# Cross-attention: two heads in column halves of TensorE, and softmax sums by pairs on GpSimd and threes on TensorE

## The chip, the core and the metric

The kernel runs on one core of one Trainium2 chip. The metric is the device time of one execution in microseconds (us). Engines are named as in the profile: PE is TensorE (PEld its weight loads), DVE is VectorE, ACT is ScalarE, POOL is GpSimd, SP is SyncE. Each has its own queue and takes its instructions in the order in which they are written; between engines there are semaphores alone.

## What is computed

One decoder layer in float32: self-attention, cross-attention, feed-forward. The change touches the cross-attention, for 16 batch rows of 224 queries and 750 context rows:

```python
q = rmsnorm(latent @ wq.T reshaped to (B, 224, 16 heads, 64), q_norm_w)
k = rmsnorm(inputs @ wk.T reshaped to (B, 750, 4 heads, 64), k_norm_w)
v = inputs @ wv.T reshaped to (B, 750, 4 heads, 64)
scores = q @ k.T                      # four query heads share one key head
attn = softmax(scores) ; out = attn @ v ; x = x + out @ wo.T
```

## The kernel before

`cross_attention` is one program for all engines. It goes through 16 batch rows, the first and the last written out and the 14 between them in a loop, and each batch row through 8 units. A unit is two query heads of one key head, 2 x 224 = 448 columns. The context is cut into 6 tiles of 125 rows, so a batch row has 48 score tiles. Its steps, by their letter in `ORDER`:

- `m` `rough_scores` (L1250) on PE, then `maximum` (L1435) on DVE: four rough maxima for the next unit. There is one bank for them, so each waits for the last maximum.
- `x` `spread_max` (L1257) on PE and `shift` (L1440, L1442) on DVE: the four maxima are spread and made ready for the next unit's scores.
- `s` `scores` (L1267, L1268) on PE into one of two banks, then `exponent` (L1343) on ACT into `expo`, a ring of 4 tiles.
- `w` `weigh_values` (L1279) on PE: the product with the values, over the six tiles of the unit. Its stationary operand is 128 columns wide: 64 of `v` and 64 of ones (or the other way round for odd key heads), so half of the output rows are the weighted sum and the other half the sum of the exponentials. The operands are float32, and each product stands in the trace as two matmuls.
- `n` `quotients` on ACT (L1351, L1352: the reciprocal as a logarithm and an exponential; L1357 the high part) and on DVE (L1452, L1453, L1455, then L1460 the low part), all on 64 rows of 448.
- `p` places for pieces, listed by unit in `PIECES`: `kv` projection of keys and values of the next batch row (`project`), `km`, `kr`, `ks` their norm and scaling (L1398, L1402 and L95 to L97, L1412), `kt` and `qt` transposes of keys (L1220) and queries (L1231) with their high and low parts (L1421, L1428 the low ones), `wo` the output projection (`output`) and its residual (L1468). Keys, values and the output use the three products of `split_matmul` (L67 to L69). The pieces and the spread use two banks in turn.

In the order before, one weighing stands between two score steps, and 3 to 5 of a unit are taken in the next one. The exponent of tile 4 waits for the weighing of tile 0 of the same unit, as the ring has 4 places. The output projection of a batch row is two pieces of 24 matmuls, in units 0 and 1 of the next one. POOL makes the low part of the context (L1501) and the squares of the keys (L1507), and is idle else. SP issues the loads. `self_attention` is not touched; in it L486 and L489 put four heads of 32 columns side by side, by the output rows that each is given.

## Time and profile before

| what | us |
|---|---|
| median of 3 runs | 4003.81 |
| lowest and highest | 3997.95 and 4004.77 |
| the profiled execution | 4006.89 |
| its span | 4004.9 |
| mean granted PE clock | 0.934 |
| PE busy | 3359.7 (84%) |
| DVE busy | 2597.3 (65%) |
| ACT busy | 1959.2 (49%) |
| POOL busy | 552.8 (14%) |
| DMA packets of the hardware queue | 25.3% of 16 engines |

The span holds the self-attention, the query projection, the cross-attention (its first score starts at 1258.3 us, its last residual at 3034.2) and the feed-forward, one after the other. The share of a busy engine over the whole span is a mean over these; the change is in the stretch from 1258 to 3035. Starts are exact in it; the length of a matmul holds its way through the array, so the distance of two starts says what one costs. "Idle before" is the idle time of the engine right before the instructions of a group.

### The profile page before, as it was taken

Reading aid. Unit: us, or ns where it says so; the run is one execution under the profiler, and the core shown is the slowest. Engines: PE = TensorE matmul, PEld = TensorE weight load, DVE = VectorE, ACT = ScalarE, POOL = GpSimd, SP = SyncE. Lnnn points to the kernel's source line nnn. Section 1 sums busy time; section 2 is a strip of 40 time slices with the busy share of each in tenths; the row PEclk is TensorE's granted clock in tenths of the full one; section 3 lists DMA queues with packets and bytes.
Section 4 is the critical chain, followed back from the end, with each engine's and each line's share of the span. In section 5 each row is a group of like instructions: output and inputs, shape, how many; then the busy total and the mean of one; then the engine's idle time right before and its main releaser. Section 6 shows DMA issues by size and latency. Waiting matters only on the chain. (4 is left out here: it accounts for less than half of the span.)

```text
span 4004.9 us, 54718 instructions
## 1 busy us (share of the span) xinstructions
PE 3359.7 (84%) x15392; PEld 2435.4 (61%) x15392; DVE 2597.3 (65%) x4511; ACT 1959.2 (49%) x4273; POOL 552.8 (14%) x526
## 2 busy tenths in 40 slices
PE   3777778786967999999999999999992899992399
PEld 2555556564755666666666666666661688771287
DVE  5666666664754666666666666766675665777853
ACT  2544444454543445544444454544443333766763
POOL 1222222231331001101110000101100110000000
PEclk9899999997988999999999999999996899996699
DMA  1000000001332111111111111111104445788874
GB/s 56 24 15 28 28 28 28 14 24 55 121 121 63 34 41 31 41 35 43 35 43 41 38 36 33 41 33 43 37 15 162 148 152 174 256 277 320 295 259 157
DMA packets 289058, 342.87 MB, mean 86 GB/s; under 512 B 137760, under 2 KB 162336, under 8 KB 287776
## 3 DMA queue, kind: packets, MB, share of 16 engines
q1 hardware_dynamic: 284608, 320.40, 25.3%
q0 software_dynamic: 4320, 20.97, 1.3%
q8 instruction: 53, 0.87, 0.1%
q14 instruction: 77, 0.63, 0.1%
HBM read 228.04 MB, written 113.25 MB: 85 GB/s over the span
## 5 line engine op out<-in xcount | busy, mean ns | idle before, releaser
L1279 PE MATMUL b_pv<-b_expo,b_v 125*128 125x448 f32 x1536 | 697.1, 546 | 0.0
L1435 DVE TENSOR_REDUCE b_neg_max<-b_max 112x1 fp32r<-112x750 f32 x512 | 480.7, 939 | 325.8 <-PE b_max L1250 319.9
L1343 ACT ACTIVATE b_expo<-b_score 125x448 f32<-125x448 f32 x768 | 415.1, 540 | 543.4 <-PE b_score L1268 410.3
L1267 PE MATMUL b_score<-b_qs,b_k_high 128*125 128x448 f32 x768 | 455.2, 593 | 28.1 <-DVE b_q_max L1442 27.8
L1250 PE MATMUL b_max<-b_k_high,b_qs 128*112 128x512 f32 (+1 forms) x1024 | 294.0, 369 | 14.2 <-DVE b_neg_max L1435 14.1
L1279 PEld LDWEIGHTS b_pv<-b_expo,b_v 125*128 125x128 f32 x1536 | 260.0, 192 | 64.1 <-issue 29.0
L1268 PE MATMUL b_score<-b_q_max,b_k_low 68*125 68x448 f32 x768 | 285.2, 371 | 0.0
L67 PE MATMUL d_prod<-f_wd_high,f_d_ot_high 128*128 128x512 f32 x336 | 132.8, 395 | 140.4 <-DVE f_d_ot_low L2334 140.3
L543 ACT ACTIVATE a_prob<-a_prob,a_neg_max 112x112 f32<-112x112 f32 (+1 forms) x512 | 215.3, 424 | 48.3 <-DVE a_inv_total L659 47.3
L1267 PEld LDWEIGHTS b_score<-b_qs,b_k_high 128*125 128x125 f32 x768 | 144.8, 189 | 149.4 <-issue 115.6
L709 POOL TENSOR_TENSOR a_prob<-a_prob,a_inv_total 112x448 f32<-112x448 f32 (+1 forms) x128 | 164.6, 1306 | 478.4 <-DVE a_inv_total L659 478.4
L1250 PEld LDWEIGHTS b_max<-b_k_high,b_qs 128*112 128x112 f32 x1024 | 168.5, 180 | 93.3 <-DVE b_neg_max L1435 47.1
L67 PE MATMUL b_piece<-b_wkv_high,b_cpair_high 128*125 128x512 f32 x384 | 183.9, 479 | 40.8 <-POOL b_cpair_low L1501 38.5
L1268 PEld LDWEIGHTS b_score<-b_q_max,b_k_low 68*125 68x125 f32 x768 | 146.6, 191 | 86.7 <-issue 84.5
L1501 POOL TENSOR_TENSOR b_cpair_low<-b_craw,b_cpair_high 128x500 fp32r<-128x500 f32 x96 | 121.8, 1275 | 547.5 <-ACT b_cpair_high L1307 546.6
L1507 POOL TENSOR_TENSOR b_square<-b_kv 125x256 f32<-125x256 f32 x96 | 60.0, 625 | 989.2 <-ACT b_kv L1314 989.2
L531 ACT ACTIVATE a_qt_high<-a_shared 128x224 fp32r<-128x224 f32 x64 | 22.9, 357 | 339.4 <-PE a_shared L437 339.4
L1918 ACT ACTIVATE f_g_out<-g_prod 128x512 f32<-128x512 f32 x168 | 99.9, 594 | 175.4 <-PE g_prod L69 174.3
L67 PE MATMUL a_shared<-a_wqkv_high,a_xnt_high 128*112 128x512 f32 x384 | 177.1, 461 | 5.5 <-DVE a_kpad_low L631 2.7
L68 PE MATMUL a_shared<-a_wqkv_high,a_xnt_low 128*112 128x512 f32 x384 | 166.1, 432 | 0.0
L69 PE MATMUL a_shared<-a_wqkv_low,a_xnt_high 128*112 128x512 f32 x384 | 164.3, 428 | 0.0
L1314 ACT ACTIVATE b_kv<-b_piece 125x512 f32<-125x512 f32 x96 | 57.4, 597 | 215.4 <-PE b_piece L69 215.4
(296 smaller groups left out, 8325.1 us busy)
## 6 DMA issues: line engine op xcount, KB each, us to landing
b_q<-qn SPq DMA_DIRECT2D x512, 56.0 KB, 2.0
b_craw<-in_ctx_t_dram SPq DMA_DIRECT2D x96, 250.0 KB, 2.7
gate<-f_g_out SPq DMA_DIRECT2D x84, 256.0 KB, 2.0
f_g_in<-gate SPq DMA_DIRECT2D x42, 512.0 KB, 3.9
up<-f_g_out SPq DMA_DIRECT2D x84, 256.0 KB, 2.3
f_o_u<-up SPq DMA_DIRECT2D x42, 512.0 KB, 9.1
f_d_p<-gated SPq DMA_DIRECT2D x72, 256.0 KB, 4.3
f_d_u<-up SPq DMA_DIRECT2D x72, 256.0 KB, 4.7
```

What stands on the lines that cost most here:

```text
L67: pe.matmul(out, sh, mh, start=start, stop=False)
L68: pe.matmul(out, sl, mh, start=False, stop=False)
L69: return pe.matmul(out, sh, ml, start=False, stop=stop)
L543: act.activation(prob[g][:, h, c], prob[g][:, h, c], ACT.Exp, bias=neg_max[:, q, h:h + 1], scale=SCALE, accum_out=total[:, q, h:h + 1]).th ...
L709: pool.tensor_tensor(pr[:, :, c0:c1], pr[:, :, c0:c1], inv_total[:, q, :, None].broadcast_to([TQ, GH, c1 - c0]), ALU.mult).then_inc(prob_d ...
L1250: m = pe.matmul(max_bank[0:TQ, c0:c1], qs[:, h, q * TQ:(q + 1) * TQ], k_high[:, j, c0:c1], start=True, stop=True)
L1267: pe.matmul(bank, k_high[:, j, cols], qs[:, 2 * u:2 * u + 2, :].rearrange("p h t -> p (h t)"), start=True, stop=False)
L1268: pe.matmul(bank, k_low[:, j, cols], q_max[u % 2][:, :, :].rearrange("p h t -> p (h t)"), start=False, stop=True).then_inc(score_done, 1)
L1279: pe.matmul(pv_bank[u % 2][:, 0:2 * SEQ], v[:, t, j // 2, pair_, :].rearrange("p a d -> p (a d)"), expo[place(u, t)][:, :], start=t == 0, ...
L1343: act.activation(expo[place(u, t)][:, :], score_bank[t % 2][0:CW, 0:2 * SEQ], ACT.Exp).then_inc(exp_done, 1)
L1435: dve.tensor_reduce(neg_max[:, s:s + 1], max_bank[0:TQ, 0:CTX], AX.X, ALU.max, negate=True).then_inc(max_done, 1)
L1501: pool.tensor_tensor(cpair[n % 2][1][:, :, :], craw[n % 2][:, :, :], bits(cpair[n % 2][0][:, :, :]), ALU.subtract).then_inc(c_low, 1)
```

## The change

The values are no longer paired with ones: `v` holds 64 columns for each key head. `weigh_values` makes one product per head, 64 columns and 224 moving columns, head 0 to the output rows 0 to 63 and head 1 to 64 to 127, in the left half of the bank. POOL adds the exponential tiles in pairs (0 and 1, 2 and 3, 4 and 5) into `summed`, and a new PE step `z`, `add_up`, multiplies the three sums with ones into the right half of the same bank, again by head in row halves. The quotients then work on 128 rows of 224. The ring has 8 places. The high and low parts of a unit's output (`l`) are taken two units later, the output projection is cut into four pieces of 12 matmuls (a half of the heads by a half of the queries), the second adding to `xout`. Root and scaling of the keys, splitting of the values, the loads and all orders move, and DVE has an order of its own. The weights of the output are laid out to fit.

```diff
-        RING = 4
+        RING = 8
...
-        v = sb("v", [CW, CT, 2, 3, XD])
+        v = sb("v", [CW, CT, KVH, XD])
+        ones = sb("ones", [CW, XD])
...
+        summed = [[sb(f"summed{i}_{j}", [CW, 2 * SEQ]) for j in range(3)] for i in range(2)]
...
-        PIECES = [[("kt", 3), ("kt", 4), None, None, ("kt", 5), ("wo", 0)],
...
+        PIECES = [[("kt", 3), ("kt", 4), ("kt", 5), ("sv", 1), ("kv", 0), None],
...
-        ORDER = ("m0 s0 p0 w3 s1 m1 p1 w4 s2 m2 w5 n0 p2 "
-                 "s3 m3 n1 w0 p3 s4 x s5 w1 n2 p4 w2 p5").split()
+        ORDER = ("m0 a2 s0 l0 p0 s1 m1 w3 w4 w5 p1 m2 s2 a0 p2 s3 z0 m3 n0 s4 a1 p3 s5 x "
+                 "p4 w0 w1 w2 p5").split()
+        DVE_ORDER = "m0 l0 m1 p0 m2 p1 m3 p2 x n0 p3 p4 p5".split()
...
+        def output_step(n):
+
+            return (1, n, 2 + n) if n < 2 else (0, n - 2, n - 2)
+
+        def summed_to(b, u, t):
+
+            return at(b, 3 * U, 3 * u + t // 2 + 1)
...
+                half, q, i = output_step(n)
+                pe.wait_ge(attn_low, at(b, U, 4 * half + 4))
+                bank = take_bank(("wo", n), wo_read, at(b, 4, i + 1))
+                for k in range(4 * half, 4 * half + 4):
...
-                pair_ = slice(0, 2) if j % 2 == 0 else slice(1, 3)
-                pe.matmul(pv_bank[u % 2][:, 0:2 * SEQ], v[:, t, j // 2, pair_, :].rearrange("p a d -> p (a d)"),
-                          expo[place(u, t)][:, :], start=t == 0, stop=t == CT - 1).then_inc(ring_used, 1)
...
+                for h in range(2):
+                    m = pe.matmul(pv_bank[u % 2][h * XD:(h + 1) * XD, 0:SEQ], v[:, t, j, :],
+                                  expo[place(u, t)][:, h * SEQ:(h + 1) * SEQ], start=t == 0, stop=t == CT - 1)
+                m.then_inc(ring_used, 1)
+
+            def add_up(b, u, _):
+
+                pe.wait_ge(summed_done, summed_to(b, u, CT - 1))
+                for i in range(3):
+                    for h in range(2):
+                        m = pe.matmul(pv_bank[u % 2][h * XD:(h + 1) * XD, SEQ:2 * SEQ], ones[:, :],
+                                      summed[u % 2][i][:, h * SEQ:(h + 1) * SEQ], start=i == 0, stop=i == 2)
+                m.then_inc(total_done, 1)
...
-                wait(act, ring_used, at(b, 48, i - 3))
+                if not (isinstance(b, int) and b == 0 and i < RING):
+                    act.wait_ge(ring_used, at(b, 48, i - RING + 1))
+                    act.wait_ge(summed_done, summed_to(b, (i - RING) // CT, (i - RING) % CT))
...
+            def reciprocals(b, u, _):
+                act.wait_ge(total_done, at(b, U, u + 1))
...
+                own.done(act.activation(recip[:, :], pv_bank[u % 2][:, SEQ:2 * SEQ], ACT.Ln))
...
+            def add_exponentials(b, u, t):
+
+                pool.wait_ge(exp_done, at(b, 48, 6 * u + 2 * t + 2))
+                if t == 0:
+                    wait(pool, total_done, at(b, U, u - 1))
+                pool.tensor_tensor(summed[u % 2][t][:, :], expo[place(u, 2 * t)][:, :], expo[place(u, 2 * t + 1)][:, :],
+                                   ALU.add).then_inc(summed_done, 1)
```

How the orders move is seen at two places. First PE, in unit 6 of the first batch row, from the first weighing that was left over from unit 5. Before, one weighing (`b_pv`) stands between score steps (`b_score`), maxima (`b_max`) and a key transpose (`b_kn`):

```order
L1279 MATMUL b_pv<-b_expo,b_v 128x448
L1267 MATMUL b_score<-b_qs,b_k_high 125x448
L1268 MATMUL b_score<-b_q_max,b_k_low 125x448
L1250 MATMUL b_max<-b_k_high,b_qs 112x512
L1250 MATMUL b_max<-b_k_high,b_qs 112x238
L1220 MATMUL b_piece<-ident,b_kn 128x125 x4
L1279 MATMUL b_pv<-b_expo,b_v 128x448
L1267 MATMUL b_score<-b_qs,b_k_high 125x448
L1268 MATMUL b_score<-b_q_max,b_k_low 125x448
L1250 MATMUL b_max<-b_k_high,b_qs 112x512
L1250 MATMUL b_max<-b_k_high,b_qs 112x238
```

And after the change, from the same weighings (L1286 for L1279, L1257 for L1250, L1274 and L1275 for L1267 and L1268, L1226 for L1220; the new `add_up` is L1295):

```order
L1286 MATMUL b_pv<-b_expo,b_v 64x224 x6
L1226 MATMUL b_piece<-ident,b_kn 128x125 x4
L1257 MATMUL b_max<-b_k_high,b_qs 112x512
L1257 MATMUL b_max<-b_k_high,b_qs 112x238
L1274 MATMUL b_score<-b_qs,b_k_high 125x448
L1275 MATMUL b_score<-b_q_max,b_k_low 125x448
L1226 MATMUL b_piece<-ident,b_kn 128x125 x4
L1274 MATMUL b_score<-b_qs,b_k_high 125x448
L1275 MATMUL b_score<-b_q_max,b_k_low 125x448
L1295 MATMUL b_pv<-b_summed_0,b_ones 64x224 x2
L1295 MATMUL b_pv<-b_summed_1,b_ones 64x224 x2
L1295 MATMUL b_pv<-b_summed_2,b_ones 64x224 x2
```

The three left-over weighings stand together, the scores follow one another, and the sums of the unit before stand between the fourth score and the last maximum.

Second DVE, in unit 5, where the keys of the next batch row are scaled (`b_kn`). Before:

```order
L1435 TENSOR_REDUCE b_neg_max<-b_max 112x1
L1412 TENSOR_TENSOR b_kn<-b_kv,b_k_root 125x512 x2
L1435 TENSOR_REDUCE b_neg_max<-b_max 112x1
L1452 TENSOR_TENSOR b_excess<-b_pv,b_recip 64x448
L1453 SCALAR_TENSOR_TENSOR b_excess<-b_excess,b_recip 64x448
L1455 SCALAR_TENSOR_TENSOR b_attn<-b_excess,b_pv 64x448
L1412 TENSOR_TENSOR b_kn<-b_kv,b_k_root 125x512 x2
L1440 CAST b_q_max<-b_qs 64x448
L1442 TENSOR_TENSOR b_q_max<-b_piece,b_own_tile 4x448
L1460 TENSOR_TENSOR b_attnt_low<-b_attn,b_attnt_high 64x448
L1412 TENSOR_TENSOR b_kn<-b_kv,b_k_root 125x512 x2
```

And after (L1429 for L1412, L1452 for the maximum, L1485 the residual, L1459 the shift, L1465 to L1468 the quotients):

```order
L1429 TENSOR_TENSOR b_kn<-b_kv,b_k_root 125x512 x2
L1452 TENSOR_REDUCE b_neg_max<-b_max 112x1
L1429 TENSOR_TENSOR b_kn<-b_kv,b_k_root 125x512 x2
L1452 TENSOR_REDUCE b_neg_max<-b_max 112x1
L1485 TENSOR_TENSOR b_xout<-b_piece,b_xres 112x512
L1457 CAST b_q_max<-b_qs 64x448
L1459 TENSOR_TENSOR b_q_max<-b_piece,b_own_tile 4x448
L1465 TENSOR_TENSOR b_excess<-b_pv,b_recip 128x224
L1466 SCALAR_TENSOR_TENSOR b_excess<-b_excess,b_recip 128x224
L1468 SCALAR_TENSOR_TENSOR b_attn<-b_excess,b_pv 128x224
L1429 TENSOR_TENSOR b_kn<-b_kv,b_k_root 125x512 x2
L1445 TENSOR_TENSOR b_qs<-b_piece,b_qs 64x448
```

The quotients and a residual stand between the second and the third pair of scalings, and the third pair, with only the low part of two query heads (L1445) between, ahead of the first maximum of unit 6.

## Rows read from the trace of the kernel before

**Rows 1.** Stretches: start:end, length, busy (instructions) by engine, PE clock, DMA share, GB/s.

```profile
1917.80:2030.10 112.30, 107.79 (x440) 72.34 (x440) 74.62 (x113) 54.91 (x103) 11.30 (x12) 0.98 0.15 38
2926.80:3007.00 80.20, 77.22 (x298) 48.39 (x298) 54.74 (x78) 38.15 (x69) 0.00 (x0) 1.00 0.04 12
```

**Rows 2.** Groups: line, engine, operation, shapes, count; busy us, mean ns; idle before.

```profile
L1279 PE MATMUL b_pv<-b_expo,b_v 125*128 125x448 f32 x1536 | 697.1, 546 | 0.0
...
L1279 PEld LDWEIGHTS b_pv<-b_expo,b_v 125*128 125x128 f32 x1536 | 260.0, 192 | 64.1 <-issue 29.0
```

**Rows 3.** Timeline of PE, last sequence: start, length, line, output, operands, count.

```profile
2950.59 0.37 PE L1268 MATMUL b_score<-b_q_max,b_k_low 68*125 68x448 f32 x1
2950.79 0.51 PE L1250 MATMUL b_max<-b_k_high,b_qs 128*112 128x512 f32 x2
2951.14 0.92 PE L1279 MATMUL b_pv<-b_expo,b_v 125*128 125x448 f32 x2
...
2952.09 0.37 PE L1268 MATMUL b_score<-b_q_max,b_k_low 68*125 68x448 f32 x1
...
2954.11 0.56 PE L1250 MATMUL b_max<-b_k_high,b_qs 128*112 128x512 f32 x2
...
2955.71 0.37 PE L1257 MATMUL b_piece<-b_eye,b_neg_max 112*4 112x448 f32 x1
```

**Rows 4.** Timeline of PE, the transposes of two query heads.

```profile
2960.63 0.55 PE L1231 MATMUL b_piece<-ident,b_q 112*128 112x112 f32 x4
2961.02 0.56 PE L1279 MATMUL b_pv<-b_expo,b_v 125*128 125x448 f32 x1
```

**Rows 5.** Timeline of PE in the self-attention, four heads in column quarters.

```profile
414.40 0.40 PE L68 MATMUL a_shared<-a_wo_high,a_attnt_low 128*112 128x512 f32 x1
414.63 0.39 PE L69 MATMUL a_shared<-a_wo_low,a_attnt_high 128*112 128x512 f32 x1
414.95 0.59 PE L486 MATMUL a_shared<-a_early,a_v 112*32 112x224 f32 x8
415.35 0.37 PE L489 MATMUL a_shared<-a_late,a_v 112*32 112x112 f32 x8
415.65 0.49 PE L67 MATMUL a_shared<-a_wqkv_high,a_xnt_high 128*112 128x512 f32 x1
415.98 0.39 PE L68 MATMUL a_shared<-a_wqkv_high,a_xnt_low 128*112 128x512 f32 x1
```

**Rows 6.** Waits, cross-attention: who waited for whom; us in total, times, longest.

```profile
PEld b_piece L67 <- DVE b_attnt_low L1460: 22.3, 15, 1.5
```

**Rows 7.** Timeline of PE where the keys of the next sequence are scaled.

```profile
1893.03 0.46 PE L1267 MATMUL b_score<-b_qs,b_k_high 128*125 128x448 f32 x1 [1.08 <-DVE b_q_max L1442]
...
1894.81 1.09 PE L1220 MATMUL b_piece<-ident,b_kn 125*128 125x125 f32 x4 [1.12 <-DVE b_kn L1412]
1895.69 1.71 PE L1279 MATMUL b_pv<-b_expo,b_v 125*128 125x448 f32 x2
```

**Rows 8.** Groups of DVE, shapes apart: the operations that the argument uses.

```profile
L1435 DVE TENSOR_REDUCE b_neg_max<-b_max 112x1 fp32r<-112x750 f32 x512 | 480.7, 939 | 325.8 <-PE b_max L1250 319.9
...
L1452 DVE TENSOR_TENSOR b_excess<-b_pv,b_recip 64x448 f32<-64x448 f32 x128 | 79.5, 621 | 10.1 <-ACT b_recip L1352 6.7
...
L1412 DVE TENSOR_TENSOR b_kn<-b_kv,b_k_root 125x512 f32<-125x512 f32 x96 | 61.3, 679 | 0.0
...
L671 DVE TENSOR_TENSOR a_attnt_low<-a_shared,a_attnt_high 128x224 fp32r<-128x224 f32 x64 | 24.8, 387 | 23.8 <-ACT a_attnt_high L557 23.5
```

**Rows 9.** Groups of ACT, shapes apart: the logarithm, and a copy half as wide.

```profile
L1351 ACT ACTIVATE b_recip<-b_pv 64x448 f32<-64x448 f32 x128 | 68.9, 538 | 75.2 <-PE b_pv L1279 75.2
...
L531 ACT ACTIVATE a_qt_high<-a_shared 128x224 fp32r<-128x224 f32 x64 | 22.9, 357 | 339.4 <-PE a_shared L437 339.4
```

**Rows 10.** Groups of POOL: its two operations in the cross-attention.

```profile
L1501 POOL TENSOR_TENSOR b_cpair_low<-b_craw,b_cpair_high 128x500 fp32r<-128x500 f32 x96 | 121.8, 1275 | 547.5 <-ACT b_cpair_high L1307 546.6
...
L1507 POOL TENSOR_TENSOR b_square<-b_kv 125x256 f32<-125x256 f32 x96 | 60.0, 625 | 989.2 <-ACT b_kv L1314 989.2
```

More of the change, by code:

```diff
@@ L1293, in last @@
                     weigh_values(NB - 1, U - 1, t)
[L1294 to L1297 removed]
+                add_up(NB - 1, U - 1, 0)
+                for n in range(2):
+                    output(NB - 1, n)
             steps(pe, lambda: first(do), slot, last)
@@ L1467, in residual @@
                     wait(dve, x2_out, at(b, 16, 0))
-                dve.tensor_tensor(xout[:, q, :], piece_bank[BANK[("wo", q)]][0:TQ, 0:D], xres[:, q, :], ALU.add).then_inc(wo_read, 1)
-            do = {"m": maximum, "x": shift, "n": quotients, "wo": residual, "km": mean_squares,
+                if half == 1:
+                    dve.wait_ge(wo_read, at(b, 4, q + 1))
+                before = xres if half == 0 else xout
+                dve.tensor_tensor(xout[:, q, :], bank[0:TQ, 0:D], before[:, q, :], ALU.add).then_inc(wo_read, 1)
@@ L1471, in _ @@
+            do = {"m": maximum, "x": shift, "n": quotients, "l": low_attn, "wo": residual, "km": mean_squares,
                   "kr": key_root, "ks": scale_keys, "kt": low_k, "qt": low_q}
             def slot(b, u, front, back):
-                walk(b, u, front, back, do)
+                walk(b, u, front, back, do, DVE_ORDER)
             def constants():
-                dve.memset(v[:, :, :, 1, :], 1.0)
+                dve.memset(ones[:, :], 1.0)
                 dve.memset(bits(k_low[XD:KROWS, :, :]), 1.0)
@@ L1489, in last @@
             def last():
-                for part in (1, 2):
-                    quotients(NB - 1, U - 1, part)
-                for q in range(NQ):
-                    residual(NB - 1, q)
+                low_attn(NB - 1, U - 2, 0)
+                quotients(NB - 1, U - 1, 0)
+                low_attn(NB - 1, U - 1, 0)
+                for n in range(2):
+                    residual(NB - 1, n)
             steps(dve, front0, slot, last, own.restart)
```

155 lines of the change are left out of this document (70 added, 85 removed), and 14 rows, old and new, of the table PIECES.

## The prediction

> **What bounds the kernel now.** I read the stretches first, with one batch row of the cross-attention as the unit. There are 16 such rows, and the change touches only them. PE is busy for 107.8 of 112.3 us, DVE for 74.6, ACT for 54.9, POOL for 11.3 [rows 1]: PE sets the time, and nobody else is near it. A busy row of PE also holds matmuls that wait in its pipeline, so I counted the work by the distance from one start to the next where nothing waits.
>
> - One `weigh_values` (L1279) is two passes of 448 columns. With the next L1267 it takes 2951.14 to 2952.09, 0.95 us; a score matmul takes 0.20 (L1268 to the next start), so two passes are 0.75, one 0.375 [rows 3]. The 190 ns of a weight load [rows 2] are hidden in it.
> - A score step is 2 x 0.205 = 0.41; a rough maximum is 2950.79 to 2951.14 = 0.35 [rows 3]; two query heads turned are 0.39 [rows 4]; a 512-column matmul of a projection is 0.23 [rows 5].
> - Per batch row: 48 weighings 36.2, 48 score steps 19.7, 32 maxima 11.1, 8 spreads 1.6, 8 query turns 3.1, 6 key turns of 4 such columns about 2.6, 72 matmuls of keys and values 16.7, 48 of the output 11.1. Sum 102.1. The row takes 112.3 [rows 1], so **about 10.2 us are waits.**
>
> Where they are: before the output projection, where the last unit's low part is just made (22.3 us in 15 times, 1.5 each [rows 6]); and where DVE scales the keys of the next row, L1267 waits 1.08 for the shift and L1220 1.12 for scaled keys, after which two passes take 1.71 where 0.92 is usual [rows 7, 3]. The rest are small waits for the maximum of DVE, 0.94 each [rows 8].
>
> **The change, part by part, per unit (8 units a batch row).**
>
> *The weighted sum.* Six times 0.75 = 4.5 us goes. In its place each tile needs two passes, and in each pass two heads of 224 columns stand in two column halves. No row of before has 64 columns of the array; the nearest has 32, four heads side by side. Its eight passes of 224 columns (L486) take 414.95 to 415.35, 0.40 us [rows 5]. One after the other they would be 8 x 0.19 = 1.5 us (0.19 is half of 0.375). So four run at once, a row of passes taking 0.20. I take the same for two: 6 x 2 x 0.195 = 2.35 us.
>
> The Trainium skill says of this, in "TensorE: Matmul & The Clock Gate", Part 3, "The mechanism", that weight loads overlap matmuls in flight only when the row group differs; column halves share their row group. By that rule every pair of passes would show its loads. The trace does not agree: the loads of L489 run while L486 streams, and the distance stays 0.20 [rows 5]. I keep 0.195; the rule's case is a rival below.
>
> *The sums.* They came free, in the ones columns of `v`. Now POOL adds three pairs and PE sums three tiles: 3 x 2 x 0.195 = 1.17 us on PE.
>
> *Entering and leaving.* L69 to L486 is 0.32 where 0.23 is usual; after L489's two passes of 112 columns (0.20 of the 0.30) L67 starts 0.10 late, and L68 follows it in 0.33, again 0.10 late [rows 5]. So a group costs 0.09 + 0.20 = 0.29, say 0.30. The new order makes three groups a unit (w3 w4 w5; the sums; w0 w1 w2): 0.90. Bounds: nothing, if the next load hides the turn, and 0.45 if halves of 64 load longer.
>
> The Trainium skill has this in "TensorEngine Tiling (Array Packing)", "Key Properties": changing the tiling mode drains the engine. The 0.30 above is what the row shows of it.
>
> Sum on PE: 2.35 + 1.17 + 0.90 = 4.4 against 4.5: 0.1 less a unit, **0.8 a batch row**, 101.3 in place of 102.1. The halving of the product is paid back by the sums and the turns. Any gain must come from the waits.
>
> *DVE.* L1452, L1453, L1455 and L1460 are 0.62 each on 64 x 448; on 128 x 224 an operation is 0.39 [rows 8]. 2.5 becomes 1.55 a unit, 7.4 a batch row off 74.6. ACT: three operations of about 0.55 become 0.36 [rows 9]. Neither is on the path except in units 5 and 6.
>
> *POOL.* Three adds of 448. Between L1507 (256 in 0.62) and L1501 (500 in 1.28) [rows 10] that is 1.15, 3.4 a unit: 11.3 + 27.5 = 39 of some 106 us. The last add of a unit can begin when the sixth exponential is there, and `add_up` stands behind m0, s0, s1, m1, three weighings, m2, s2 and s3: about 5.5 us of PE work. The add, and a square and a low part ahead of it on POOL (1.9), hide there. Without that cover the sum would stall PE by what is left of 3.0 us. POOL's reads might slow DVE; I put that at nothing, since 0.94 of the maximum is from PSUM.
>
> *Order and ring.* With eight exponential tiles ACT waits for no weighing of the same unit (it lost time, but PE did not). What is left of waits I walked through with the new order. Maxima on PE can follow one another by 1.66 us (2950.79 to 2954.11 is two steps [rows 3]). From m0 to m1 there is 0.35 + 0.82 = 1.17 of work: 0.5 short in units 3 and 5, where no PE piece stands at p0, and 0.1 in five others: 1.5. From m3 to the spread 1.60 is needed (2954.11 to 2955.71 [rows 3]) and 1.17 is there: 0.45 short in units 0, 4, 5 and 6: 1.8. From m1 to m2 (weighings) and m2 to m3 nothing. In unit 5 DVE now has the refinement of the root, six L1412 of 0.68 [rows 8], a residual, and its usual 4 x 0.94, 1.55 of quotients, a copy, a shift and the low part of two query heads: some 12 us (an estimate) against 11.6 on PE, and the last two L1412 stand right ahead of the first maximum of unit 6. I count 2 us of PE wait there. The wait before the output goes (its first piece now stands in unit 1, its halves in units 1, 2, 5 and 7), also most waits for the shift, such as the 1.08 of [rows 7]: three weighings and m0, 1.8 us, now stand between `x` and the next score. Together 1.5 + 1.8 + 2 = **5.3 in place of 10.2.**
>
> *Sum.* A batch row 101.3 + 5.3 = 106.6, against 112.3: 5.7. 14 such rows give 80. The first row gets half an output more and the last one less, which cancels; together they lose some waits and half an output's tail, 10 us. So 90 less. The profiled execution took 4006.9 us, 3.1 over the median 4003.8: 4006.9 - 90 - 3.1 = **3914 us**.
>
> **The rivals.**
>
> - *The turns are cheaper and the waits all but gone.* For it: the drain of a short pass may lie under queued work. With 0.15 a turn, 0.45 x 128 = 58 less; with 2 us of waits a row instead of 5.3, 50 less. 3914 - 58 - 50 = 3806; with one of the two, 3860. Against it: L69 to L486 shows the drain in a dense stream.
> - *The order saves nothing.* New waits take the place of the old, at the maxima or at `add_up` behind POOL. Only the 0.8 a row and the end are left: 4004 - 14 - 6 = 3984. For it: unit 5 is as full on DVE as before.
> - *The halves do not stream side by side* (slower than before). The place is the two passes of each tile in L1286 and L1295: in the program the two passes of one head stand together, and if the second head waits for the first's second pass, or if its loads show, each pair of passes costs more than 0.195. There are 18 pairs a unit, 2304 in all. The gain of 90 us is gone at 0.04 us a pair. With a load of 64 columns in the open, between the 0.11 of the 32-column loads in L486's case and 0.19 [rows 2], it is 0.13 x 2304 = 300 us: 4215. Wholly in a row, 0.19 a pair, 4350. With half of the overlap 4130. Against it: L486, but with quarters, not halves.
>
> The rule of the Trainium skill that is told above ("TensorE: Matmul & The Clock Gate", Part 3) would lead to this case.
>
> **How the numbers follow.** Forecast 0.55; turns cheaper or waits gone 0.15; order saves nothing 0.15; halves not side by side 0.12; something else, such as POOL late everywhere, 0.03. 0.2% (8 us) is about what a measurement of this kernel can tell from no change. The forecast's own bounds: turns at 0.45 add 58, waits between 3 and 8 a row move it by 35 either way: 3870 to 3970. The range takes in half of the first rival and the second: 3840 to 3990, with about 0.18 outside. Faster: 0.55 + 0.15 + most of the second rival, 0.11, is 0.81. Same: 0.05. Slower: 0.14.
>
> **What would show it.** In the profile after: L1286 starts in twos, some 7 ns apart, and pairs 0.19 to 0.20 apart; 0.09 more before a group and 0.20 behind it; three L1295 pairs of passes in 1.2 us with no wait on POOL; DVE's quotients at 0.39; a batch row of 106 to 107 us with DVE at 67; the wait of L67 for `b_attnt_low` gone; the longest wait of PE in unit 6. The prediction is wrong if pairs are 0.3 or more apart, if a batch row waits over 8 us, or if the granted clock falls from 0.98 with the narrower work. That a clock row falls is seen before only after PE waited over 1 us [rows 7].

## The result, and the profile after

| what | before | changed |
|---|---|---|
| median, us | 4003.81 | 3980.21 |
| lowest and highest | 3997.95 and 4008.32 | 3977.42 and 3980.93 |
| profiled execution, its span | 4006.89, 4004.9 | 3977.42, 3975.7 |

The ratio is 0.9941, 95% interval 0.9926 to 0.9955. The change saves 24 us. The forecast was 90 us less (3914): the time lies inside the range, on the side that was foretold, and the gain is about a quarter of the forecast one. In short: the new products cost PE what was forecast, but its waits did not shrink, because DVE's queue comes late to the maxima that PE waits for; most of the 24 us comes from PE's clock.

The page of the changed kernel (busy time by engine, then groups: line, output and operands, count, busy us, mean ns, idle before):

```profile
PE 3302.9 (83%) x18464; PEld 2414.7 (61%) x18464; DVE 2535.9 (64%) x4543; ACT 1845.5 (46%) x4273; POOL 992.7 (25%) x910
...
L1534 POOL TENSOR_TENSOR b_summed<-b_expo 125x448 f32<-125x448 f32 x384 | 445.4, 1166 | 648.9 <-ACT b_expo L1365 648.8
...
L1286 PE MATMUL b_pv<-b_expo,b_v 125*64 125x224 f32 x3072 | 346.9, 361 | 0.0
...
L1286 PEld LDWEIGHTS b_pv<-b_expo,b_v 125*64 125x64 f32 x3072 | 197.8, 136 | 114.6 <-issue 55.5
...
L1295 PE MATMUL b_pv<-b_summed,b_ones 125*64 125x224 f32 x1536 | 173.5, 361 | 0.0
```

The adds on POOL are there at 1.17 us each, the sums on PE never wait for them (idle before L1295 is 0.0), and the loads of 64 columns take 136 ns where those of 128 took 192 [rows 2]. Next the stretch of one batch row, from its first score to that of the next row; its columns are those of [rows 1]:

```profile
1911.20:2021.80 110.60, 104.21 (x634) 70.98 (x633) 70.88 (x115) 47.70 (x102) 38.76 (x36) 1.00 0.16 39
```

A row takes 110.6 us where 106.6 was forecast and 112.3 was there [rows 1]. DVE lost 3.7 us (7.4 was forecast), ACT 7, POOL gained 27.

Of the 112.3, a part was never a wait. Two neighbouring rows of the kernel before, and one microsecond in the second, in the same columns (the last but two is the granted clock, as a share of 2.4 GHz):

```profile
1694.68:1805.47 110.79, 106.27 (x440) 71.22 (x441) 74.57 (x113) 54.95 (x103) 11.30 (x12) 1.00 0.15 39
1805.47:1917.78 112.31, 107.78 (x441) 72.35 (x441) 74.65 (x113) 54.93 (x103) 11.31 (x12) 0.98 0.15 38
...
1895.20:1896.20 1.00, 1.00 (x5) 0.84 (x4) 0.97 (x2) 0.26 (x1) 0.00 (x0) 0.50 0.92 220
```

Both rows run the same instructions. In the second PE is at half its clock (1.2 GHz in place of 2.4) for some 3 us right behind two waits of over 1 us [rows 7], and the row is 1.5 us longer. Twelve of the fourteen rows in the loop are like that, two are not. After the change the clock is 1.00 in every one of the fourteen, though PE waits 1.35 us in one place of each row, and once 1.43 in the first of them. **At full clock the change moves a row from 110.8 to 110.6 us**, 0.2 us; 12 x 1.5 = 18 us of the 24 are the clock, which fell behind two waits that the new order does not have. By starts in the two traces: the 14 rows give 18.9 us of the 29.2 us of span (112.08 and 110.73 on average), the first and last row together 4.2 (207.5 to 203.3), and the cross-attention began 5.6 us earlier, behind unchanged work, where the kernels below scatter by as much.

**Were the halves side by side?** The timeline of PE after the change, last batch row: start, length, line, operands, count, idle before.

```profile
2954.02 0.57 PE L1257 MATMUL b_max<-b_k_high,b_qs 128*112 128x512 f32 x2 [0.31 <-DVE b_neg_max L1452]
2954.51 1.36 PE L1286 MATMUL b_pv<-b_expo,b_v 125*64 125x224 f32 x12
2955.80 0.59 PE L1257 MATMUL b_max<-b_k_high,b_qs 128*112 128x512 f32 x2
2956.23 0.37 PE L1274 MATMUL b_score<-b_qs,b_k_high 128*125 128x448 f32 x1
```

Twelve passes of 224 columns take 2954.51 to 2955.80 = 1.29 us. By their starts they come in twos 7 ns apart; the second two come 0.24 us after the first (2954.51 and 2954.75), and all others 183 to 190 ns after those before them. Three weighings are 6 x 0.19 = 1.14; of the 0.15 above it, 0.05 goes behind the first two and 0.10 at the end of the group. The maximum behind the group takes 0.43 to the next start where [rows 3] has 0.35, and one ahead of a group takes at least 0.44 by the starts of a row. So a turn in and out costs 0.09 + 0.15 + 0.08, about 0.3, as forecast.

**Where PE waits.** The waits in the cross-attention after the change (who for whom, us in total, times, longest):

```profile
PE b_max L1257 <- DVE b_neg_max L1452: 68.2, 82, 1.4
...
PE b_piece L1264 <- DVE b_neg_max L1452: 16.9, 67, 1.0
```

By the distances of starts a row holds 110.6 - 101.3 = 9.3 us of waits. Those over 0.1 us lie before the second maximum of a unit (L1257: 0.63, 1.01, 1.29, 1.51 and 0.62 in units 2, 3, 5, 6 and 7, 5.1 together), before the spread (L1264: 1.6) and for a bank, L1226, L1237 and L67 behind low parts and a residual (1.8). The forecast had 1.5, 1.8 and 2 for unit 6, and nothing for banks. What DVE does ahead of the longest of them, at the end of unit 5 (timeline of DVE, then the maximum on PE):

```profile
1994.40 0.62 DVE L1459 TENSOR_TENSOR b_q_max<-b_piece,b_own_tile 4x448 fp32r<-4x448 f32 x1
1995.05 0.39 DVE L1465 TENSOR_TENSOR b_excess<-b_pv,b_recip 128x224 f32<-128x224 f32 x1
1995.47 0.39 DVE L1466 SCALAR_TENSOR_TENSOR b_excess<-b_excess,b_recip 128x224 f32<-128x224 f32 x1
1995.90 0.39 DVE L1468 SCALAR_TENSOR_TENSOR b_attn<-b_excess,b_pv 128x224 f32<-128x224 f32 x1
1996.20 1.28 DVE L1429 TENSOR_TENSOR b_kn<-b_kv,b_k_root 125x512 f32<-125x512 f32 x2
1997.52 0.63 DVE L1445 TENSOR_TENSOR b_qs<-b_piece,b_qs 64x448 fp32r<-64x448 f32 x1
1998.18 0.94 DVE L1452 TENSOR_REDUCE b_neg_max<-b_max 112x1 fp32r<-112x750 f32 x1
...
1999.17 0.60 PE L1257 MATMUL b_max<-b_k_high,b_qs 128*112 128x512 f32 x2 [1.35 <-DVE b_neg_max L1452]
```

PE wrote the first maximum's scores at 1995.97 (its matmul started there); DVE reads them 2.2 us later, since the spread's shift, the quotients, a key scaling and a low part are queued ahead. In units 1 to 3 it is the same with other contents:

```profile
1938.27 0.61 DVE L1459 TENSOR_TENSOR b_q_max<-b_piece,b_own_tile 4x448 fp32r<-4x448 f32 x1 [2.25 <-PE b_piece L1264]
1938.91 0.39 DVE L1465 TENSOR_TENSOR b_excess<-b_pv,b_recip 128x224 f32<-128x224 f32 x1
1939.34 1.06 DVE L1466 SCALAR_TENSOR_TENSOR b_excess<-b_excess,b_recip 128x224 f32<-128x224 f32 x1
...
1938.90 1.26 POOL L1519 TENSOR_TENSOR b_cpair_low<-b_craw,b_cpair_high 128x500 fp32r<-128x500 f32 x1
```

DVE stands idle for 2.25 us for the spread, which is behind 12 projection matmuls on PE, with the quotients behind it (experiment 5 shows that they could have run). And L1466, usually 0.39, takes 1.06 beside an operation of POOL.

### The profile page after: what moved, and what is told of

The parts are those of the page before. It is cut to its first block and busy times, and to the rows that moved or that the text cites. A ratio compares the mean times of both kernels' runs of the same rounds, so it can differ in the third digit from the quotient of the medians.

```text
span 3975.7 us, 62419 instructions
## 1 busy us (share of the span) xinstructions
PE 3302.9 (83%) x18464; PEld 2414.7 (61%) x18464; DVE 2535.9 (64%) x4543; ACT 1845.5 (46%) x4273; POOL 992.7 (25%) x910
## 5 line engine op out<-in xcount | busy, mean ns | idle before, releaser
L1452 DVE TENSOR_REDUCE b_neg_max<-b_max 112x1 fp32r<-112x750 f32 x512 | 480.0, 937 | 482.5 <-PE b_max L1257 478.1
L1365 ACT ACTIVATE b_expo<-b_score 125x448 f32<-125x448 f32 x768 | 405.8, 542 | 555.0 <-PE b_score L1275 549.3
L1534 POOL TENSOR_TENSOR b_summed<-b_expo 125x448 f32<-125x448 f32 x384 | 445.4, 1166 | 648.9 <-ACT b_expo L1365 648.8
L1257 PE MATMUL b_max<-b_k_high,b_qs 128*112 128x512 f32 (+1 forms) x1024 | 299.5, 374 | 71.0 <-DVE b_neg_max L1452 71.0
L1286 PE MATMUL b_pv<-b_expo,b_v 125*64 125x224 f32 x3072 | 346.9, 361 | 0.0
L1274 PE MATMUL b_score<-b_qs,b_k_high 128*125 128x448 f32 x768 | 294.4, 383 | 0.1
L1275 PE MATMUL b_score<-b_q_max,b_k_low 68*125 68x448 f32 x768 | 282.8, 368 | 0.0
L1257 PEld LDWEIGHTS b_max<-b_k_high,b_qs 128*112 128x112 f32 x1024 | 146.4, 176 | 214.2 <-issue 103.8
L1286 PEld LDWEIGHTS b_pv<-b_expo,b_v 125*64 125x64 f32 x3072 | 197.8, 136 | 114.6 <-issue 55.5
L67 PE MATMUL d_prod<-f_wd_high,f_d_ot_high 128*128 128x512 f32 x336 | 133.0, 396 | 138.8 <-DVE f_d_ot_low L2360 138.7
L67 PE MATMUL b_piece<-b_wkv_high,b_cpair_high 128*125 128x512 f32 x384 | 156.2, 407 | 44.4 <-POOL b_cpair_low L1519 38.9
L67 PE MATMUL a_shared<-a_wqkv_high,a_xnt_high 128*112 128x512 f32 x384 | 175.4, 457 | 5.6 <-DVE a_kpad_low L631 2.8
L1295 PE MATMUL b_pv<-b_summed,b_ones 125*64 125x224 f32 x1536 | 173.5, 361 | 0.0
L1274 PEld LDWEIGHTS b_score<-b_qs,b_k_high 128*125 128x125 f32 x768 | 143.6, 187 | 30.4 <-issue 1.1
```

Source lines behind the costliest of these rows:

```text
L67: pe.matmul(out, sh, mh, start=start, stop=False)
L1257: m = pe.matmul(max_bank[0:TQ, c0:c1], qs[:, h, q * TQ:(q + 1) * TQ], k_high[:, j, c0:c1], start=True, stop=True)
L1274: pe.matmul(bank, k_high[:, j, cols], qs[:, 2 * u:2 * u + 2, :].rearrange("p h t -> p (h t)"), start=True, stop=False)
L1275: pe.matmul(bank, k_low[:, j, cols], q_max[u % 2][:, :, :].rearrange("p h t -> p (h t)"), start=False, stop=True).then_inc(score_done, 1)
L1286: m = pe.matmul(pv_bank[u % 2][h * XD:(h + 1) * XD, 0:SEQ], v[:, t, j, :], expo[place(u, t)][:, h * SEQ:(h + 1) * SEQ], start=t == 0, stop ...
L1295: m = pe.matmul(pv_bank[u % 2][h * XD:(h + 1) * XD, SEQ:2 * SEQ], ones[:, :], summed[u % 2][i][:, h * SEQ:(h + 1) * SEQ], start=i == 0, st ...
```

## The experiments

The theories set against each other, in words: DVE's queue is late for the first maximum of a unit and PE pays at the second; POOL's new adds hold DVE up; the passes and turns of PE itself are the price; the new order alone is at fault or to thank. The kernel before, timed beside each of them, took 4003.1 to 4005.7 us, so a difference of 3 us between two of them means nothing. "Row" is the median distance from one batch row to the next in the loop, by starts.

### 1. POOL's adds made short

```diff
-                pool.tensor_tensor(summed[u % 2][t][:, :], expo[place(u, 2 * t)][:, :], expo[place(u, 2 * t + 1)][:, :],
+                pool.tensor_tensor(summed[u % 2][t][:, 0:8], expo[place(u, 2 * t)][:, 0:8], expo[place(u, 2 * t + 1)][:, 0:8],
```

> POOL adds only the first 8 of 448 columns of each pair of exponential tiles (most of the sum is left out), all waits and matmuls stay. In the changed kernel's trace the two DVE operations that read two SBUF operands (L1466, L1473) last 0.39 us, but 1.06 to 1.32 us in some 30 of 128 cases each, when a POOL operation of 448 or 500 columns runs; 59 us of DVE in sum. Theory A (POOL holds DVE up, DVE is then late for the first maximum of the next unit, and PE waits for it): both operations keep 0.39 but for the few beside a context tile, the PE waits of 0.6 and 1.0 us before the second maximum in units 2 and 3 shrink by some 0.6 each and that in unit 6 also, 1.5 to 2.5 us a batch row of 110.6: 3945 to 3958 us. Theory B (the stretching lies beside other waits): the operations shorten, the time stays within 6 us of 3980.

(The sums are filled with a constant once, ahead of the loop.) Measured 3967.39 us, ratio 0.9902 (0.9885 to 0.9918): 13 less than the changed kernel; row 110.0. That is between the two theories: more than B allows and less than A asks. The groups of DVE, of the changed kernel:

```profile
L1473 DVE TENSOR_TENSOR b_attnt_low<-b_attn,b_attnt_high 128x224 fp32r<-128x224 f32 x128 | 81.6, 637 | 24.6 <-ACT b_attnt_high L1376 21.7
...
L1466 DVE SCALAR_TENSOR_TENSOR b_excess<-b_excess,b_recip 128x224 f32<-128x224 f32 x128 | 76.6, 598 | 4.4
```

and of this one:

```profile
L1466 DVE SCALAR_TENSOR_TENSOR b_excess<-b_excess,b_recip 128x224 f32<-128x224 f32 x128 | 71.1, 556 | 4.4
...
L1473 DVE TENSOR_TENSOR b_attnt_low<-b_attn,b_attnt_high 128x224 fp32r<-128x224 f32 x128 | 49.9, 390 | 25.4 <-ACT b_attnt_high L1376 22.0
```

L1473 is back at 0.39: the adds had stretched it. L1466 is nearly as before, as it stands beside POOL's low part of the context (L1519), which this kernel keeps. The waits in units 2 and 3 stayed, unit 5's went from 1.29 to 1.00, unit 7's from 0.62 to 0.31. So the adds cost 13 us: real, but not what ate the forecast.

### 2. The new order and ring with the old products

The orders, pieces, ring and split output of the change, with `v` paired with ones, two passes of 448 columns a weighing, no sums on POOL or PE, and quotients on 64 x 448:

```diff
-                for h in range(2):
-                    m = pe.matmul(pv_bank[u % 2][h * XD:(h + 1) * XD, 0:SEQ], v[:, t, j, :],
-                                  expo[place(u, t)][:, h * SEQ:(h + 1) * SEQ], start=t == 0, stop=t == CT - 1)
-                m.then_inc(ring_used, 1)
+                pair_ = slice(0, 2) if j % 2 == 0 else slice(1, 3)
+                pe.matmul(pv_bank[u % 2][:, 0:2 * SEQ], v[:, t, j // 2, pair_, :].rearrange("p a d -> p (a d)"),
+                          expo[place(u, t)][:, :], start=t == 0, stop=t == CT - 1).then_inc(ring_used, 1)
```

> The new order, the ring of 8, the four output pieces and the later high and low parts, but the products as before: values beside ones, 128 columns, 448 moving, quotients on 64 rows of 448, no adds on POOL and none on PE. PE work by the distances of starts is 102.1 us a batch row against 101.3 with halves. If the small gain comes from the order and the halves with their sums are worth about nothing: 3970 to 3995. If the halves gave it: 4000 or more. If the halves cost something through POOL and DVE: below 3970.

Measured 4021.22 us, ratio 1.0038 (1.0026 to 1.0051); row 113.0. The order alone is slower than before by 15 us. The halves, the sums and the short quotients together are worth 41 us on top of it; this run does not take them apart. That turns the forecast around: it gave the products 0.8 us a row and the order the rest.

### 3. Four passes in the place of twelve in `add_up`

Only the first of the three sums is multiplied with ones.

```diff
-                for i in range(3):
-                    for h in range(2):
...
+                for h in range(2):
+                    m = pe.matmul(pv_bank[u % 2][h * XD:(h + 1) * XD, SEQ:2 * SEQ], ones[:, :],
+                                  summed[u % 2][0][:, h * SEQ:(h + 1) * SEQ], start=True, stop=True)
```

> PE multiplies only one of the three added tiles with ones (two of three sums are left out): 4 passes in place of 12, 0.78 us less of PE a unit, nothing else changed. If PE work sets the time between the waits: 0.78 x 128 = 100 us less, 3880. If the waits for maxima take the place of it, as the distance of two maxima has to be 1.66 us: 3930 or more.

Measured 3901.36 us, ratio 0.9739 (0.9723 to 0.9755): 79 less, where 100 were expected. Two neighbouring rows, in the columns of [rows 1]:

```profile
1460.86:1567.57 106.71, 99.75 (x570) 67.12 (x569) 71.87 (x115) 46.90 (x102) 38.81 (x36) 0.98 0.16 41
1567.57:1672.77 105.20, 98.25 (x570) 66.43 (x569) 71.80 (x115) 46.90 (x102) 38.84 (x36) 1.00 0.17 41
```

At full clock a row takes 105.1, 5.5 less. The eight passes fewer in each unit are 8 x 4 x 0.19 = 6.1 a row, and in unit 5 the wait for the second maximum grew from 1.29 to 1.87, which takes 0.6 back. In six of the fourteen rows, and in the first batch row, the clock is at half for some 3 us behind that wait, and the row is 1.6 longer. Over 16 rows that makes 97 - 9 - 11 = 77 of the 79 us. PE is the engine that bounds: what is taken off it comes out at the end, less what waits and the clock take back.

### 4. PE adds all six tiles, POOL nothing

```diff
-                for i in range(3):
+                for i in range(CT):
...
-                                      summed[u % 2][i][:, h * SEQ:(h + 1) * SEQ], start=i == 0, stop=i == 2)
+                                      expo[place(u, i)][:, h * SEQ:(h + 1) * SEQ], start=i == 0, stop=i == CT - 1)
```

> No adds on POOL: PE multiplies all six exponential tiles of a unit with ones (12 products of 224 columns in column halves, not 6), from a ring of 12 tiles. PE gets 6 more pairs of passes a unit, 6 x 0.195 = 1.2 us, 150 us in all; POOL no longer holds DVE up, worth 13 us by the run with short adds. So 3980 + 150 - 13 = 4117 us if PE work sets the time; less than 4060 if the added work fills waits for maxima.

Measured 4134.46 us, ratio 1.0325 (1.0308 to 1.0342): 154 more than the changed kernel, 17 above what was expected; row 120.2, 9.5 more, where 8 units x 6 pairs of passes x 0.19 are 9.1. The passes come out at their price, and POOL's three adds a unit spare PE them. The rest is waits and clock: a key transpose in unit 0 (L1225) waits 1.1 longer, the second maxima of units 5 and 7 wait 0.6 less in all, now that POOL adds nothing, and in four rows the clock falls behind the transpose's wait of 1.50, 1.6 us each.

### 5. Quotients ahead of the shift in units 1 to 3

```diff
-        DVE_ORDER = "m0 l0 m1 p0 m2 p1 m3 p2 x n0 p3 p4 p5".split()
+        DVE_EARLY = "m0 l0 m1 p0 m2 p1 m3 p2 n0 x p3 p4 p5".split()
...
-                walk(b, u, front, back, do, DVE_ORDER)
+                walk(b, u, front, back, do, DVE_EARLY if u in (1, 2, 3) else DVE_ORDER)
```

> Only DVE's order: in units 1, 2 and 3, where a projection of keys and values stands before the spread on PE and DVE sits idle for 2.3 us, the quotients go before the shift and not behind it. Theory A (the first maximum of the next unit is late because the quotients stand ahead of it): the PE waits of 0.6 and 1.0 us in units 2 and 3 go, 1.3 to 1.7 us a batch row, 3955 to 3962 us. If DVE's sum of work sets it: no change, 3980.

Measured 3963.23 us, ratio 0.9894 (0.9878 to 0.9911): 17 less; row 109.3. The 2.25 us of idle time in front of the shift now hold the quotients; the wait in unit 2 (0.63) is gone and that of unit 3 went from 1.01 to 0.37.

### 6. DVE's order alone, in three places

As in 5; the copy of the queries out of the shift and ahead of the last maximum, with the piece p2; and in unit 5 the third key scaling earlier. Nothing on PE, ACT or POOL moves.

```diff
-        DVE_ORDER = "m0 l0 m1 p0 m2 p1 m3 p2 x n0 p3 p4 p5".split()
+        DVE_ORDER = "m0 l0 m1 p0 m2 p1 c p2 m3 x n0 p3 p4 p5".split()
+        DVE_EARLY = "m0 l0 m1 p0 m2 p1 c p2 m3 n0 x p3 p4 p5".split()
+        DVE_KEYS = "m0 l0 m1 p0 m2 p1 p3 c p2 m3 x n0 p4 p5".split()
...
-            def shift(b, u, _):
+            def copy_queries(b, u, _):
 
                 wait(dve, score_done, at(b, 48, 6 * (u - 1)))
                 dve.tensor_copy(q_max[u % 2][0:XD, :, :], bits(qs[0:XD, 2 * u:2 * u + 2, :]))
+
+            def shift(b, u, _):
+
```

> DVE's order alone: the copy for the next unit's shift is a step of its own and stands before the last maximum, as does the piece at p2; in units 1 to 3 the quotients stand before the shift; in unit 5 the third pair of key scalings stands before the last maximum, where DVE waited 2.4 us for PE. No instruction is added or left out on any engine. Theory A (what DVE has queued between the last maximum of one unit and the first of the next makes PE wait 5.1 us a batch row before the second maximum, and 1.8 us for a bank): 3 to 4.5 us a batch row, 3912 to 3935 us. Theory B (DVE is late by its sum of work, or by POOL): over 3960.

Measured 3927.64 us, ratio 0.9808 (0.9792 to 0.9825): 53 less than the changed kernel and 76 less than before, inside what theory A gave; row 107.2. Its waits:

```profile
PE b_max L1261 <- DVE b_neg_max L1456: 35.0, 60, 1.1
...
PE b_piece L1268 <- DVE b_neg_max L1456: 17.7, 68, 1.0
```

The waits for the second maximum went from 68.2 to 35.0 us, per row from 5.1 to 2.8, and of those for banks only one of 0.57 is left. This is most of what the forecast was missing (66 us), got by the order of one engine's queue. What is left shows in unit 7 (DVE, POOL and PE):

```profile
1983.76 1.19 DVE L1473 SCALAR_TENSOR_TENSOR b_excess<-b_excess,b_recip 128x224 f32<-128x224 f32 x1
1984.99 0.39 DVE L1475 SCALAR_TENSOR_TENSOR b_attn<-b_excess,b_pv 128x224 f32<-128x224 f32 x1
1985.40 0.63 DVE L1449 TENSOR_TENSOR b_qs<-b_piece,b_qs 64x448 fp32r<-64x448 f32 x1
1986.06 0.94 DVE L1456 TENSOR_REDUCE b_neg_max<-b_max 112x1 fp32r<-112x750 f32 x1
...
1983.57 1.14 POOL L1541 TENSOR_TENSOR b_summed<-b_expo 125x448 f32<-125x448 f32 x1 [2.10 <-ACT b_expo L1369]
...
1987.06 0.59 PE L1261 MATMUL b_max<-b_k_high,b_qs 128*112 128x512 f32 x2 [1.01 <-DVE b_neg_max L1456]
```

An add of POOL has stretched a quotient by 0.8 us right ahead of the first maximum, and a low part of 0.63 stands there as well.

### 7. Only the copy moved

```diff
-        DVE_ORDER = "m0 l0 m1 p0 m2 p1 m3 p2 x n0 p3 p4 p5".split()
+        DVE_ORDER = "m0 l0 m1 p0 m2 p1 c m3 p2 x n0 p3 p4 p5".split()
```

> Of the former only the copy (0.38 us, 0.66 where POOL runs beside it) moved before the last maximum. Theory A: the five waits before the second maximum (units 2, 3, 5, 6, 7) each shrink by about 0.38, 1.9 us a batch row, 3950 to 3957 us. Theory B: within 5 us of 3980.

Measured 3972.77 us, ratio 0.9919 (0.9902 to 0.9936): 7 less; row 110.2. Far less than expected. With 5 giving 17, some 28 of the 53 us of experiment 6 belong to p2 ahead of the last maximum and to the scaling in unit 5, or to the steps together; they were not taken apart further.

### 8. As 6, the low part of a unit's output on POOL

```diff
-            def low_attn(b, u, _):
-                dve.wait_ge(attn_high, at(b, U, u + 1))
...
+            def low_attn(b, u, _):
+                pool.wait_ge(attn_high, at(b, U, u + 1))
```

> As the kernel with DVE's new order, and the low part of a unit's output (L1473 of the changed kernel, two operands in SBUF, 1.3 us beside a POOL add in some 35 of 128 cases) made by POOL. DVE loses 0.39 to 1.3 us a unit between the first and the second maximum. If that operation is still on the path: 5 to 15 us less than that kernel. If it is hidden behind the wait for PE's next maximum: the same within 4 us. If POOL makes it late for the quotients: slower.

Measured 3937.46 us, ratio 0.9827 (0.9811 to 0.9844): 10 more than 6; unit 5 takes 13.76 where it took 13.05. DVE is shorter by eight operations a row and later all the same: the waits for the second maxima are as in 6, and the one before the spread in unit 5 grew from 0.44 to 1.15. Why the last maximum is late there was not taken further.

### 9. The old products in the order of 6

The edit of experiment 2 on the kernel of experiment 6; of it, the steps that go:

```diff
-            do = {"s": scores, "m": rough_scores, "x": spread_max, "w": weigh_values, "z": add_up,
+            do = {"s": scores, "m": rough_scores, "x": spread_max, "w": weigh_values,
...
-            do = {"kv": squares, "a": add_exponentials}
+            do = {"kv": squares}
```

> The products as before (values beside ones, 448 columns, quotients on 64 rows of 448, no adds) with the new PE order and the DVE order that took 3927.6 us with the halves. What the halves with their sums are worth once DVE is not late. By PE's work alone, 102.1 against 101.3 us a batch row: 13 us more, 3941. If DVE's longer quotients (0.62 for 0.39, four a unit) still count: 3950 to 3985. In the first DVE order the difference was 41 us (4021 and 3980).

Measured 4018.77 us, ratio 1.0040 (1.0025 to 1.0054); row 112.8. Against 6 the halves and sums are worth 91 us, though they take only 0.1 us a unit off PE's own work. The timeline of PE in its unit 4:

```profile
1992.73 0.37 PE L1282 MATMUL b_score<-b_q_max,b_k_low 68*125 68x448 f32 x1
1992.94 0.36 PE L1281 MATMUL b_score<-b_qs,b_k_high 128*125 128x448 f32 x1
1993.14 0.37 PE L1282 MATMUL b_score<-b_q_max,b_k_low 68*125 68x448 f32 x1
1994.61 0.37 PE L1271 MATMUL b_piece<-b_eye,b_neg_max 112*4 112x448 f32 x1 [1.10 <-DVE b_neg_max L1459]
```

DVE between the third maximum of that unit (1991.09) and the fourth:

```profile
1992.07 0.42 DVE L1420 TENSOR_REDUCE b_mean_sq<-b_square 125x4 f32<-125x256 f32 x1
1992.40 0.37 DVE L1464 CAST b_q_max<-b_qs 64x448 fp32r<-64x448 f32 x1
1993.29 0.42 DVE L1420 TENSOR_REDUCE b_mean_sq<-b_square 125x4 f32<-125x256 f32 x1 [0.51 <-POOL b_square L1539]
1993.62 0.93 DVE L1459 TENSOR_REDUCE b_neg_max<-b_max 112x1 fp32r<-112x750 f32 x1
```

and PE's waits in the cross-attention:

```profile
PE b_piece L1271 <- DVE b_neg_max L1459: 50.8, 67, 1.2
PE b_max L1264 <- DVE b_neg_max L1459: 30.8, 102, 1.1
```

PE waits 81.6 us for maxima where 6 waits 52.7. In the changed kernel 1.28 us of sums stand on PE between the fourth score and the last maximum, and DVE catches up beneath them; the old products put those passes into the weighings, where no maximum needs the time. By the starts of one row the waits over 0.1 us are 9.8 us in 9 and 5.3 in 6. That makes 4.5 of the 5.5 us a row; about 1 is work. The reading with the sums as cover is from this trace; no kernel moved the sums alone. This kernel also has DVE's four quotients back at 0.62 (DVE is busy for 75.1 us a row where 6 has 71.1), and no run takes the two apart. What stands ahead of the last maximum above is not them, but pieces and the copy, which the order of 6 has put there.

### 10. As 6, with the short adds of 1

```diff
-                pool.tensor_tensor(summed[u % 2][t][:, :], expo[place(u, 2 * t)][:, :], expo[place(u, 2 * t + 1)][:, :],
+                pool.tensor_tensor(summed[u % 2][t][:, 0:8], expo[place(u, 2 * t)][:, 0:8], expo[place(u, 2 * t + 1)][:, 0:8],
```

> The kernel with DVE's new order, and POOL adds only the first 8 of 448 columns (most of the sum is left out). What POOL's hold on DVE costs where DVE is less late. In the first order it was 13 us. If it is still on the path: 3912 to 3918. If the new order hides it: 3924 to 3930.

Measured 3910.67 us, ratio 0.9772 (0.9756 to 0.9789): 17 less than 6; row 106.1. L1461, the copy, which in 6 stands beside an add, is 0.72 there on average (first line) and 0.39 here (second):

```profile
L1461 DVE CAST b_q_max<-b_qs 64x448 fp32r<-64x448 f32 x128 | 92.3, 721 | 0.1
```

```profile
L1461 DVE CAST b_q_max<-b_qs 64x448 fp32r<-64x448 f32 x128 | 49.8, 389 | 0.1
```

### 11. As 6, with one weighing split off the group

```diff
-                 "p4 w0 w1 w2 p5").split()
+                 "w0 p4 w1 w2 p5").split()
```

> The kernel with DVE's new order, and on PE the weighing of tile 0 before the piece at p4 and not behind it: in the 4 of 8 units that have a PE piece there, one more group of column halves is entered and left. No instruction is added. By the forecast's 0.30 a turn: 4 x 0.30 x 16 = 19 us more, 3947. If a turn hides behind the stream: 3928. DVE gets the low parts of the queries 0.4 us later in three units, which could add up to 10 us.

Measured 3942.18 us, ratio 0.9849 (0.9832 to 0.9865): 14.5 more than 6; row 0.9 more, for four turns a row: 0.23 each. Waits moved as well and nearly cancel: the one before the spread in unit 5 grew from 0.44 to 1.21, those for the second maxima of units 5 to 7 shrank by 0.9 in all. In units 0 and 4, where the waits are as in 6, the unit is 0.23 and 0.29 longer: near the 0.30 of the forecast.

### 12. As 6, query and root pieces behind the first maximum

```diff
-        DVE_KEYS = "m0 l0 m1 p0 m2 p1 p3 c p2 m3 x n0 p4 p5".split()
+        DVE_LATE = {4: "m0 l0 m1 p0 m2 p1 c p2 m3 x n0 p3".split(),
+                    5: "m0 P4 l0 m1 P5 p0 m2 p1 p3 c p2 m3 x n0".split(),
+                    6: "m0 P4 l0 m1 p0 m2 p1 c p2 m3 x n0 p3".split(),
+                    7: "m0 P4 l0 m1 p0 m2 p1 c p2 m3 x n0 p3".split()}
...
+                if kind in "pP":
+                    piece = PIECES[u - (kind == "P")][n]
```

> The kernel with DVE's new order (3927.6 us), and in units 4 to 7 the low part of two query heads (0.63 us) and, in unit 4, the refinement of the root (four operations of 0.18) go behind the first maximum of the next unit instead of ahead of it. Theory (PE waits at the second maximum for whatever DVE does between the last maximum of one unit and the first of the next): the wait in unit 5 goes from 0.92 to about 0.1, in unit 6 from 0.32 to nothing, in unit 7 from 1.17 to about 0.5. 1.8 to 2.0 us a batch row, 27 to 30 in all: 3898 to 3902 us. Rival (it is the hold of DVE's operations by POOL, or a work that only moves: the moved operation then stands ahead of the second maximum and delays the third): 3915 to 3928 us, with the waits at the third maximum.

Measured 3914.55 us, ratio 0.9781 (0.9764 to 0.9797): 13 less than 6, less than half of what the theory gave and at the edge of the rival's range (the work only moves), and the fastest version that leaves nothing out: 89 us under the kernel before. The waits that were aimed at went as expected (unit 5 from 0.92 to 0.37, unit 6 to nothing, unit 7 from 1.17 to 0.37), but the operations came out at the spread of unit 5 (DVE, then PE):

```profile
1854.50 2.49 DVE L1437 TENSOR_TENSOR b_kn<-b_kv,b_k_root 125x512 f32<-125x512 f32 x4
1856.90 1.33 DVE L1465 CAST b_q_max<-b_qs 64x448 fp32r<-64x448 f32 x1
1858.16 0.67 DVE L1496 TENSOR_TENSOR b_xout<-b_piece,b_xres 112x512 f32<-112x512 f32 x1
1858.76 0.92 DVE L1460 TENSOR_REDUCE b_neg_max<-b_max 112x1 fp32r<-112x750 f32 x1
...
1859.81 0.36 PE L1272 MATMUL b_piece<-b_eye,b_neg_max 112*4 112x448 f32 x1 [1.04 <-DVE b_neg_max L1460]
```

Unit 5 is 0.5 us longer, units 6 and 7 are 1.2 shorter. Unit 5 is full on DVE, whatever stands first.

## Why the prediction was right and wrong

**The halves side by side: right.** Passes in twos 7 ns apart, pairs 0.183 to 0.190 apart where 0.195 was taken, in every group; only the second pair of a group is 0.24 behind the first, which belongs to the turn. The rival in which they do not stream together is out.

The rule of the Trainium skill told in the prediction ("TensorE: Matmul & The Clock Gate", Part 3, "The mechanism") would have put 136 ns of load in the open for each pair; the trace does not agree, for column halves any more than for the quarters of [rows 5].

**Turns, sums, quotients, POOL: right.** A turn is about 0.3 by the starts and 0.23 to 0.29 by experiment 11; three sums take 1.28 with their turn's end; L1465 and L1468 are 0.39; POOL's add is 1.17 for the 1.15 taken, and POOL is busy for 38.8 us a row (39). L1295 never waits. PE's own work of 101.3 a row stands: experiments 3 and 4 take passes away and add them at their price.

**The wait before the output: right that it goes.** L67 for `b_attnt_low`, 22.3 us in 15 times [rows 6], is 3.7 in 2 times. But its 1.5 each was the idle time of the weight loads; PE itself stood idle for 0.77 there:

```profile
1816.34 0.48 PE L67 MATMUL b_piece<-b_wo_high,b_attnt_high 128*112 128x512 f32 x1 [0.77 <-DVE b_attnt_low L1460]
```

**The count of the waits in the new order: this is the step that failed.** "5.3 in place of 10.2" was wrong at both ends.

- The 5.3 are 9.3. The walk held PE's passes against DVE's 0.94 of a maximum, and counted DVE's other work only in unit 5. The second maximum waits for the first to be read, and the first stands behind the shift, quotients and pieces of the unit before: 5.1 us a row for the 1.5 forecast there and 2 for unit 6. The banks of the pieces (1.8) were left out. The spread was right (1.6 for 1.8). Experiment 6 moved nothing but DVE's queue and got 53 us back.
- The 10.2 held 1.5 us a row of PE at half clock, which the prediction saw (1.71 for 0.92 [rows 7]) and booked as a wait. So the waits were 8.7 and became 9.3: they grew where they were to be halved. The clock's part went, and is three quarters of the measured gain; no step of the forecast had it as a gain of its own, so that much of the right direction is luck.

Four us a row too few, over 14 rows, are 56 of the 66 us by which the median misses. The first and last row gave 4.2 for the 10 forecast, two rows of before had only 110.8 to give (3 us), and the profiled execution now lies 2.8 under its median, not 3.1 above (6 us); the earlier start (5.6) goes the other way.

**"POOL's reads might slow DVE; I put that at nothing": wrong.** The maximum, which was the reason given, is indeed untouched (0.94, beside POOL or not). But what stands ahead of it is not. Set against the means of 0.39, 0.40 and 0.38 without an add or a low part beside them, L1473, L1466 and L1457 are some 61 us longer over the kernel, 3.8 a batch row, which is why DVE is at 70.9 and not at 67. On the path 13 us of it lie in experiment 1 and 17 in experiment 10.

**The rival "the order saves nothing"** gave 3984 and is within 4 us of the median, and its mechanism, new waits at the maxima in the place of the old, is what the trace shows. That the number fits so well is luck in part: its 20 us were to be 0.8 a row of PE's work and the ends, and a row gained 0.2 at full clock, with 18 us from the clock. It named `add_up` behind POOL too, which never waited. "The longest wait of PE in unit 6" came true, at the second maximum.

What was not foreseen by any of the cases is experiment 2: without the halves the order costs 15 us. The products' worth is not their own 0.1 us a unit; by the trace of experiment 9 it lies in where they put passes, with DVE's shorter quotients as a part that no run has priced.

## What to carry to other kernels

When an order is changed by hand, walk the queue of the second engine as closely as that of the first: for each operation that PE waits for, list what stands ahead of it there since the last such one, and what that itself waits for. A long in-order wait with ready work behind it is the cheapest thing to move. And before a gap is counted as waits, look at the granted clock row by row: two rows with the same instructions and different lengths tell the two apart.
